# First stage of an attention block: every tile transposed by TensorE, values one tile a slot, keys and queries moved

## The edit

All 16 tiles are transposed by TensorE and copied by ScalarE; the DMA transposes of this stage are gone. VectorE normalises all tiles but 6, 10 and 14, which ScalarE does. The values go one tile a slot, eight tiles behind. Key rotation and latents move one slot later. The merged weights are made in slot 7, in the values' PSUM, and copied by ScalarE. The first two queries stand between the last slot and the last projection. The loads of three weights change places on GpSimd's queue. `ln_at(rt)` gives the semaphore and the count that tell that tile rt is normalised.

```diff
-NPE = 8
+ACT_NORM = (6, 10, 14)
@@ SyncE
             for rt in range(RT_F):
-                sp.wait_ge(x_ln, rt + 1)
+                sp.wait_ge(*ln_at(rt))
                 if rt + NXT < RT_F:
                     load(rt + NXT)
-                if rt >= NPE:
-                    if rt >= 2 * GR:
-                        sp.wait_ge(t_PB, rt // GR - 1)
-                    sp.dma_start_transpose(
...
@@ TensorE
+            def merge_qk(half):
+                k = X_AT["M", half]
+                if half == 0:
+                    te.wait_ge(d_wqk, 32)
+                wait_x(k)
+                for h in range(8 * half, 8 * (half + 1)):
+                    mm = te.matmul(psX[k % 2][0:64, h % 8 * 64:(h % 8 + 1) * 64],
+                                   wqnt_b[:, h * 64:(h + 1) * 64], wknt_b[:, h * 64:(h + 1) * 64],
+                                   start=True, stop=True)
+                mm.then_inc(t_X, 1)
...
             for rt in range(RT_F):
                 g = rt // GR - 1
-                if g >= 1 and rt % GR == 0:
-                    values(GR * g - 2)
-                    values(GR * g - 1)
                 if g >= 0 and rt % GR == 0:
                     project_a(g)
-                if rt < NPE:
-                    transposes(rt)
+                transposes(rt)
                 if g >= 0 and rt % GR == 0:
                     project_b(g)
                 if g >= 0 and rt % GR == 1:
                     squares(g)
-                if g >= 0 and rt % GR == 3:
-                    values(GR * g)
-                    values(GR * g + 1)
-                if rt == NPE + 1:
-                    te.wait_ge(a_slab, 2 * NPE)
-                    merge_qk()
-                if rt == NPE + 2:
...
-                    first_query(0, psP[1])
-                    first_query(1, psP[0])
-            values(RT_F - GR - 2)
-            values(RT_F - GR - 1)
+                if rt == GR + 3:
+                    merge_qk(0)
+                    merge_qk(1)
+                if rt >= 2 * GR:
+                    values(rt - 2 * GR)
+            values(RT_F - 2 * GR)
+            values(RT_F - 2 * GR + 1)
+            te.wait_ge(a_slab, 2 * RT_F)
...
+            first_query(0)
+            first_query(1)
             project_a(RT_F // GR - 1)
+            values(RT_F - 2 * GR + 2)
             project_b(RT_F // GR - 1)
+            values(RT_F - 2 * GR + 3)
@@ ScalarE
+            def merge_out(half):
+                k = X_AT["M", half]
+                if half == 0:
+                    ac.wait_ge(v_wq, 1)
+                ac.wait_ge(t_X, k + 1)
+                ac.activation(wq3[:, half * 8:(half + 1) * 8, 0:64],
+                              psX[k % 2][0:64, :].rearrange("p (h c) -> p h c", c=64),
+                              AF.Identity, scale=qnw_b[:, 0:1]).then_inc(x_X, 1)
...
-                if g >= 1 and rt % GR == 0:
-                    values_out(GR * g - 2)
-                    values_out(GR * g - 1)
-                if rt < NPE:
-                    slab_out(rt)
-                else:
+                if rt in ACT_NORM:
                     norm(rt)
+                slab_out(rt)
                 if g >= 0 and rt % GR == 0:
                     square(g)
                 if g >= 0 and rt % GR == 1:
                     inv_rms(g)
-                if g >= 0 and rt % GR == 3:
-                    values_out(GR * g)
-                    values_out(GR * g + 1)
-            values_out(RT_F - GR - 2)
-            values_out(RT_F - GR - 1)
+                if rt == GR + 3:
+                    merge_out(0)
+                    merge_out(1)
+                if rt >= 2 * GR:
+                    values_out(rt - 2 * GR)
+            for rt in range(RT_F - 2 * GR, RT_F - GR):
+                values_out(rt)
             square(RT_F // GR - 1)
@@ VectorE
-                if rt < NPE:
+                if rt in ACT_NORM:
+                    norm_bias(rt)
+                else:
                     norm(rt)
-                else:
-                    norm_bias(rt)
-                if g >= 0 and rt % GR == 1:
+                if g >= 0 and rt % GR == 2:
                     rope_keys(g)
-                if g >= 0 and rt % GR == 2:
+                if g >= 0 and rt % GR == 3:
                     latents(g)
...
-                if rt == NPE + 3:
-                    ve.wait_ge(v_kp, 2)
-                    query(0, psP[1][:, 0:512], psP[1][:, 512:1024])
-                if rt == NPE + 6:
-                    ve.wait_ge(v_kp, 3)
-                    query(1, psP[0][:, 0:512], psP[0][:, 512:1024])
...
+            ve.wait_ge(v_kp, RT_F // GR - 1)
+            for i in range(2):
+                query(i, psP[i][:, 0:512], psP[i][:, 512:1024])
+            ve.wait_ge(v_qx, 2)
             rope_keys(RT_F // GR - 1)
             latents(RT_F // GR - 1)
```

More of the change, by code:

```diff
@@ L42 @@
 NLN = 4
-NPE = 8
+ACT_NORM = (6, 10, 14)
 X_USES = []
 for _rt in range(RT_F):
-    if _rt >= 2 * GR and _rt % GR == 0:
-        X_USES += [("V", GR * (_rt // GR - 2) + i, half) for i in (2, 3) for half in (0, 1)]
     if _rt >= GR and _rt % GR == 1:
         X_USES.append(("R", _rt // GR - 1))
-    if _rt >= GR and _rt % GR == 3:
-        X_USES += [("V", GR * (_rt // GR - 1) + i, half) for i in (0, 1) for half in (0, 1)]
-X_USES += [("V", RT_F - GR - 2 + i, half) for i in (0, 1) for half in (0, 1)]
+    if _rt == GR + 3:
+        X_USES += [("M", 0), ("M", 1)]
+    if _rt >= 2 * GR:
+        X_USES += [("V", _rt - 2 * GR, half) for half in (0, 1)]
+X_USES += [("V", RT_F - 2 * GR + i, half) for i in range(GR) for half in (0, 1)]
 X_USES.append(("R", RT_F // GR - 1))
@@ L272, in build_full @@
         p_eps, p_V1, p_blk = sem("p_eps"), sem("p_V1"), sem("p_blk")
-        v_wq, v_stat, x_ln = sem("v_wq"), sem("v_stat"), sem("x_ln")
+        v_wq, v_stat = sem("v_wq"), sem("v_stat")
+        v_ln, a_ln = sem("v_ln"), sem("a_ln")
         a_lnrs, a_rstd, a_sq, a_lns, a_rs = sem("a_lnrs"), sem("a_rstd"), sem("a_sq"), sem("a_lns"), sem("a_rs")
-        d_T = [sem(f"d_T{i}") for i in range(NLN)]
         t_T, a_slab = sem("t_T"), sem("a_slab")
@@ L280, in build_full @@
         p_row = sem("p_row")
-        t_wqk, v_wqk, p_one = sem("t_wqk"), sem("v_wqk"), sem("p_one")
+        p_one = sem("p_one")
         t_S, t_O, t_Qa, t_Qb = sem("t_S"), sem("t_O"), sem("t_Qa"), sem("t_Qb")
@@ L292, in build_full, with ln_at @@
         as_ = Ev(ST, nc, "a_self")
+        wq3 = wqbaug_b[0:64, 0:NH * 192].rearrange("p (h c) -> p h c", c=192)
+        def ln_at(rt):
+            if rt in ACT_NORM:
+                return a_ln, ACT_NORM.index(rt) + 1
+            return v_ln, rt + 1 - len([a for a in ACT_NORM if a < rt])
         blk = E(nc.Block())
@@ L307, in _sync @@
             for rt in range(RT_F):
-                sp.wait_ge(x_ln, rt + 1)
+                sp.wait_ge(*ln_at(rt))
                 if rt + NXT < RT_F:
                     load(rt + NXT)
-                if rt >= NPE:
-                    if rt >= 2 * GR:
-                        sp.wait_ge(t_PB, rt // GR - 1)
-                    sp.dma_start_transpose(
-                        out=slab[rt // GR % 2][:, :].rearrange("p (t r) -> p t r", r=512)[
-                            :, :, rt % GR * 128:(rt % GR + 1) * 128],
-                        in_=lnb[rt % NLN][:, :]).then_inc(d_T[rt % NLN], 16)
             for pi in range(NH):
@@ L387, in _pool @@
             pl.wait_ge(p_one, 3)
-            pl.wait_ge(v_stat, 1)
+            pl.wait_ge(v_stat, 2)
             pl.dma_start(out=wqkva_b[:, :], in_=wqkva_d[:, :]).then_inc(d_wqkva, 16)
-            pl.wait_ge(v_stat, 3)
+            pl.wait_ge(v_stat, 4)
+            pl.dma_start(out=wqnt_b[:, :], in_=wqnt_d[:, :]).then_inc(d_wqk, 16)
+            pl.dma_start(out=wknt_b[:, :], in_=wknt_d[:, :]).then_inc(d_wqk, 16)
             pl.dma_start(out=cosk_b[:, :], in_=cosk_d[:, :]).then_inc(d_rope, 16)
@@ L394, in _pool @@
             pl.dma_start(out=wkvbv_b[:, :], in_=wkvbv_d[:, :]).then_inc(d_wkvbv, 16)
-            pl.wait_ge(v_stat, 5)
+            pl.wait_ge(v_stat, 6)
             pl.dma_start(out=wqbaug_b[0:64, 0:NH * 192], in_=wqbaug_d[:, :]).then_inc(d_wq, 16)
-            pl.dma_start(out=wqnt_b[:, :], in_=wqnt_d[:, :]).then_inc(d_wqk, 16)
-            pl.dma_start(out=wknt_b[:, :], in_=wknt_d[:, :]).then_inc(d_wqk, 16)
             for rt in range(RT_F):
@@ L421, in transposes @@
             def transposes(rt):
-                te.wait_ge(x_ln, rt + 1)
+                te.wait_ge(*ln_at(rt))
                 for half in range(2):
@@ L437, in project_a @@
                     te.wait_ge(d_wqkva, 16)
[L438 to L442, removed]
+                te.wait_ge(a_slab, 2 * GR * (g + 1))
                 if g >= 1:
@@ L484, in values, with first_query @@
                               stop=True).then_inc(t_X, 1)
[L487 to L496, removed]
+            def merge_qk(half):
[8 more added lines that the diff above has]
+                mm.then_inc(t_X, 1)
```

(58 more changed lines are left out.)

## What the kernel has to compute

```python
# attention on LN(x)
q   = rms_norm(LN(x) @ wq_a, q_w) @ wq_b           # 16 heads, 64 plain + 64 rotary columns
ckv = LN(x) @ wkv_a                                # 64 latent + 64 rotary key columns
kv  = rms_norm(ckv[..., :64], kv_w) @ wkv_b        # plain keys and values of the heads
k   = concat(k_nope, rope(k_pe))                   # k_pe is shared by the heads
q   = concat(q_nope, rope(q_pe))
o   = softmax(q k^T * 128**-0.5) v                 # per head
x   = x + LN(o @ wo)
# feed-forward with a gated LoRA
x   = x + LN(LN(x) @ W.T + b + top2_of_8_lora(LN(x)))
```

## Where the time went without the edit

| | us |
|---|---|
| median of 3 runs (lowest, highest) | 596.0 (595.22, 596.95) |
| profiled execution, its own time | 596.65 |
| its span on the slowest core (the eight: 591.5 to 595.1) | 595.1 |
| busy: PE, ACT, DVE | 477.6, 325.9, 313.1 |
| 171 exponentials (ACT L790), idle before them | 230.6, 10.5 |
| key rotation (DVE L906): VectorE idle before it, for PE L454 | 41.2 |
| values evictions (ACT L756), 24 of them | 13.0, 0.595 each |
| ScalarE's small statistics: L700, L703 (a tile); L735, L747, L750 (a group) | 0.29, 0.20; 0.59, 0.68, 0.63 each |
| transposes on TensorE (PE L429): idle before them, for DVE L885 | 44.6 |

### Profiler output for the unedited kernel

One profiled execution on the slowest core, in us unless ns is written; L12 is line 12 of the kernel. 1 busy time (PEld: TensorE's weight loads), 2 busy tenths in 40 slices (PEclk: granted clock), 3 DMA queues, 4 the chain that ended last, 5 costly groups with the idle time before them and its releaser, 6 DMA issues.

```text
span 595.1 us, 10051 instructions; the slowest of 8 cores (591.5 to 595.1 us)
## 1 busy us (share of the span) xinstructions
PE 477.6 (80%) x3904; PEld 249.7 (42%) x3904; DVE 313.1 (53%) x575; ACT 325.9 (55%) x349; POOL 24.2 (4%) x58
## 2 busy tenths in 40 slices
PE   0138483767999999999999998948999999999974
PEld 0123230222555555555555555423444444444431
DVE  3575929404444454444444442293657667685643
ACT  1244556644899999999999999300202102022022
POOL 3140000007000000000000000000000000000000
PEclk9999575857899999999999999979999999999988
DMA  8998348335999992000000003551133241113111
GB/s 226 236 267 280 141 107 177 71 72 77 160 175 177 168 172 53 11 10 12 10 11 10 10 11 84 169 155 36 70 107 143 69 144 71 36 72 105 37 70 71
DMA packets 51807, 60.75 MB, mean 102 GB/s; under 512 B 43440, under 2 KB 43440, under 8 KB 47664
## 3 DMA queue, kind: packets, MB, share of 16 engines
q1 hardware_dynamic: 47328, 44.05, 26.6%
q0 software_dynamic: 4432, 16.06, 16.6%
HBM read 57.29 MB, written 8.39 MB: 110 GB/s over the span
## 4 chain that ended last, share of the span: by engine, by line
PE 41%; ACT 40%; DVE 8%; DMA 5%; issue 4%; SPq 0%; DVEq 0%; ACTq 0%
ACT eS L790 37%; PE psF L640 18%; PE psW L617 8%; DMA xtmp<-x_full 5%; PE psA L447 4%; DVE st L868 2%; PE psB L454 2%; PE psX L482 2%; PE psS L556 1%; PE psF L653 1%; PE psF L650 1%; PE psW L631 1%; DVE st6c L1028 1%; DVE xr L1024 1%; ACT V L756 1%
## 5 line engine op out<-in xcount | busy, mean ns | idle before, releaser
L790 ACT ACTIVATE eS<-psS 128x1536 bf16<-128x1536 f32 x171 | 230.6, 1524 | 10.5 <-PE psS L556 10.4
L556 PE MATMUL psS<-QX,cT 128*128 128x512 bf16 x512 | 142.5, 388 | 15.0 <-ACT eS L790 14.8
L640 PE MATMUL psF<-Wt,lnT 128*128 128x512 bf16 x512 | 117.2, 384 | 3.8 <-DVE xr L1094 3.8
L579 PEld LDWEIGHTS psO<-V,eS 128*128 128x128 bf16 x2048 | 89.5, 98 | 46.0 <-issue 2.4
L579 PE MATMUL psO<-V,eS 128*128 128x65 bf16 x2048 | 97.1, 194 | 0.8 <-ACT eS L790 0.8
L640 PEld LDWEIGHTS psF<-Wt,lnT 128*128 128x128 bf16 x512 | 50.3, 99 | 64.5 <-issue 6.9
L556 PEld LDWEIGHTS psS<-QX,cT 128*128 128x128 bf16 x512 | 38.0, 98 | 54.8 <-ACT eS L790 28.9
L617 PE MATMUL psW<-wo_b,woL 128*128 128x512 bf16 x224 | 49.5, 379 | 4.1 <-ACT a_sb L820 3.8
L932 DVE CAST QX<-psO 64x512 bf16<-64x512 f32 x30 | 20.5, 683 | 56.0 <-PE psO L539 56.0
L868 DVE BATCH_NORM_STATS2 st<-xtmp 128x6 f32<-128x512 f32 x64 | 39.5, 678 | 19.8 <-DMA xtmp<-x_full 19.7
L429 PE MATMUL psP<-ident_b,lnb 128*128 128x128 bf16 x128 | 13.3, 286 | 44.6 <-DVE lnb L885 44.6
(11 more groups left out here) (111 smaller groups left out, 429.9 us busy)
## 6 DMA issues: line engine op xcount, KB each, us to landing
xtmp<-x_full SPq DMA_DIRECT2D x16, 1024.0 KB, 11.4
Wt<-wt POOLq DMA_DIRECT2D x16, 512.0 KB, 54.7
xr<-x_full SPq DMA_DIRECT2D x8, 1024.0 KB, 7.3
out<-xr SPq DMA_DIRECT2D x7, 1024.0 KB, 3.9
wo_b<-wo POOLq DMA_DIRECT2D x1, 4096.0 KB, 32.5
wqkva_b<-wqkva POOLq DMA_DIRECT2D x1, 1024.0 KB, 16.1
out<-xr SPq DMA_DIRECT2D x4, 256.0 KB, 2.4
agw_b<-agw POOLq DMA_DIRECT2D x1, 544.0 KB, 78.0
```

What stands on the lines that cost most here:

```text
L556: mm = te.matmul(psS[e % NS][:, j * 512:(j + 1) * 512], cT[:, kt * 128:(kt + 1) * 128], QX[i % 3][:, :], start=True, stop=True)
L579: mm = te.matmul(psO[i % 2][:, t * 65:(t + 1) * 65], eS[e % NE][:, j * 512 + t * 128:j * 512 + (t + 1) * 128], Vsb[kt][:, h * 65:(h + 1) * ...
L640: te.matmul(psF[:, c * 512:(c + 1) * 512], lnT2[q % 2][:, t * 128:(t + 1) * 128], Wt_sb[t][:, c * 512:(c + 1) * 512], start=(t == 0), stop ...
L790: ac.activation(eS[e % NE][:, 0:n], psS[e % NS][:, 0:n], AF.Exp, scale=SCALE).then_inc(a_exp, 1)._wait_ge(t_S, e + 1)
```

## On the chip

The edit saved 0.94% of the run time.

The changed kernel takes 590.48 us (median of 4 runs, 589.8 to 590.92) against 596.02 us before (4 runs); the ratio is 0.9906, 95% interval 0.9888 to 0.9923. The profiled execution took 590.92 us, with a span of 589.4 us on core 7, the slowest (the eight: 581.0 to 589.4 us). The times of the kernels are medians of the executions in which both dies kept pace; those in which the cores of one die ran several per cent longer at a lower granted clock are left out.

The account below looks back on a forecast made before the run. It took the first stage, ahead of a nearly full ScalarE, to set the change: fourth projection 3 us sooner, plus some clock gain, first exponential 3 to 4 us earlier, carried one for one to 592.5 us, range 586 to 599.

Parts of the forecast that it names:

- the second projection 7 us sooner, at 68 us: First stage: with VectorE's stop and the values' bouncing removed, the second projection follows the merged weights at about 68 us.
- the sum: First-stage projection starts added up: second about 68 us, third near 94, fourth near 124, only 3 us sooner than before.
- VectorE stops at the key rotation, and the change removes the stop: Early periods: VectorE waits at key rotation for the projection's second half, partly why they last 30 us; the change removes this.
- the list of ScalarE's work makes it 25 to 27 us a group, and the last period longer: Per four tiles: evictions 8 us, values 4.8, normalisation 2.1, statistics about 4, plus projection waits; about 4 us more before the fourth.
- the sign of the other side: Slower case, chance 0.20: TensorE stays at low clock, last period 22 us becomes 30, first exponential 3 us late, 599 us.
- the clock decides the rest: Projections' first halves: at the second half's speed each saves 2.7 us; the fuller TensorE should get some of that.
- what the first stage gains reaches the end one for one: From the first exponential on, work is unchanged and ScalarE nearly full to about 370 us, so first-stage gains or losses carry through.

## Afterwards

### Why the prediction was right, and where it was not

The forecast was 592.5 us, faster by 3.5 us; measured were 590.48 us, faster by 5.5 us (ratio 0.9906, 0.9888 to 0.9923). Periods are here the times from the start of one group's projection to the start of the next; what a part is worth is worked out from its ratio to the kernel before on the same chip.

**The main cause** is the values' place. Before, the values of four tiles stood in a row just ahead of the next projection and went to and fro between two PSUM buffers, a matmul of 0.6 us and a copy of 0.6 us in turn. With the values alone put back into bursts, the changed kernel took 594.30 us (ratio 0.9974), and its first period was 29.4 us instead of 23.4 us (means of the cores): 4.1 us of the gain hang on it. The new place is also a group later, so that the first period holds no values at all; in the second period, which holds four tiles either way, the burst cost 1.9 us. How much is due to the spreading and how much to the delay was not taken apart.

The values need company: with only them moved in the kernel before, the first period fell from 29.9 to 25.9 us, but the time rose to 599.21 us. VectorE then stood 4.5 us instead of 0.6 us at the merged weights, the early start was lost there, and the third projection waited 7.5 us for a DMA transpose (core 4). Keys and latents one slot later are the second part: put back alone, 593.44 us, 3.3 us slower. Another part costs: with tiles 8 to 15 transposed by DMA again and all else as changed, the kernel took 586.14 us, so that doing them on TensorE, the largest part of the edit, costs 3.6 us (4.3 us by the two times). The merged weights, the first queries and the share of the normalisations were not taken out by themselves, and the parts need not add up to the whole.

**Step: the second projection 7 us sooner, at 68 us.** On the slowest core it came at 65.6 us, 9.7 us sooner. The slots' share there was 4.9 us (period 30.5 to 25.6 us); the mean of the cores was 6.5 us, near the forecast. The other 4.8 us came from a term that the sum left out: the first projection started at 40.0 us instead of 44.8 us. The projection weights' load waits for one more tile of statistics, and its issue moved from 11.4 to 15.4 us on that core, so that the row tiles came through earlier. With only the loads changed in the kernel before, the statistics of the fourth tile started at 20.0 us instead of 24.9 us, all projections came 3 us earlier and the time fell by 2.6 us, to 593.24 us. In the changed kernel it was worth nothing in the median: with the old loads it took 590.47 us. There the first projection was 2.4 us later and the fourth only 0.5 us; 1.25 us of the difference lie in the clock of the second and third projection, and the rest stays open.

In the profiled execution the forecast's sum is thus partly lucky: on the slowest core the three periods together became only 0.9 us shorter (82.1 to 81.2 us), where the sum had 3 us, and the early start that it left out brought the fourth projection's gain to 5.8 us.

**Step: VectorE stops at the key rotation, and the change removes the stop.** It did stop before, for 4.9 us in the first period of the slowest core. But with the rotation and the latents alone put back, it waited there between none and 2.5 us on the eight cores, and the first period still grew by 2.0 us. What counts is that 2.1 us of rotation and 1.4 us of latents stand ahead of statistics and normalisations which ScalarE and TensorE wait for; the stop was half of a reason. Nor did the change remove it everywhere: at the third projection VectorE still waits 9.3 us for the rotation on the slowest core, off the chain of waits, where it costs nothing.

**Step: the list of ScalarE's work makes it 25 to 27 us a group, and the last period longer.** Right in size. The second period took 25.0 us on the mean and 25.8 us on the slowest core, where ScalarE was busy for 17.8 us; the forecast's list adds up to 18.9 us, with the first half of the projection on top. The last was forecast at 30 us with the queries and two values tiles in it, and took 29.8 us on the slowest core against 22.0 us before. That DMA transposes bring it back to 23.1 us on the mean shows that the transposes on TensorE and their copies by ScalarE fill it together. That the copies alone do, as the forecast had it, is not shown: in the chain of waits of that core the transposes hold 17% of the last period and the copies 7%.

**Step: the sign of the other side.** The forecast named a last period of 30 us as the mark of a slower kernel of 599 us, but its own sum has that period too (94 to 124 us). The mark could not tell the two apart; it came, and the kernel was faster.

**Step: the clock decides the rest.** Right, and more than was said: it decides which core is last. The fuller TensorE was to shorten the first halves of the projections; the four together took 2.3 us less on the mean, but only 0.6 us less on the slowest core. With the same program, core 5 ran the first halves of the second and third projection in 3.61 us each, at a granted clock of 1.00 around the third, and started its first exponential at 124.6 us; core 7 took 5.49 and 6.23 us, with a granted clock of 0.50 from 86 to 92 us, up to the start of the third, and 0.60 in the next 6 us, and started at 132.1 us. The Trainium skill, TensorE: Matmul & The Clock Gate, section What's actually happening, gives two levels of this clock, 1.2 and 2.4 GHz. The trace agrees: weight loads of one projection followed one another by 0.43 us on the low level, and a second half of 16 matmuls took 3.6 us, 0.22 us each, on the high one. With matmuls of no use in three of TensorE's waits and ahead of two projections, the first exponential came within 123.5 to 126.6 us on all cores; the time, 588.12 us with a ratio of 0.9825 to 0.9898, is not clear of the change's.

**Step: what the first stage gains reaches the end one for one.** On the slowest core, 5.1 us at the first exponential became 5.7 us at the end. It is no rule: with the DMA transposes kept, the last core's first exponential came 7.3 us earlier than in the changed kernel and the time fell by 4.3 us; the exponentials then took 238.4 us from first to last instead of 236.9 us (means). Where the remaining microsecond or two went was not traced.

### What to carry to other kernels

Work that goes to and fro between two engines over two buffers is dear just in front of the next stage; here it paid to give it one piece a slot and a group later, but only beside the other moves, since by itself it lost 3.2 us to waits that it uncovered; look at those before counting the gain. When a transpose moves from a DMA queue to TensorE, it takes time on TensorE and its eviction 2 us a tile on the engine that copies from PSUM; here that cost more than the DMA transposes' waits. And where a change touches several parts, take each one out by itself: here one part gave 4.1 us, one 3.3 us, one cost 3.6 us, and one that is worth 2.6 us alone was worth nothing beside the others.

### What the runs showed of the hardware that was not expected

- Eight cores with one program and one schedule fell into different patterns of TensorE's clock: in the changed kernel the first exponential started between 124.6 and 132.1 us, before between 134.0 and 137.2 us. The slowest core makes the time, so a gain on the mean of the cores can be lost on one.
- A later issue of weight loads made the work that needs them start earlier: the projection weights were asked for 3.9 us later on core 7, and the first projection started 4.8 us earlier; with only the loads changed in the kernel before, it started 3.5 us earlier on the mean (41.0 instead of 44.5 us).
